# GpSimd's h and u instructions in four pieces, the batch test moved to GpSimd, and masks that wait for a masking three tiles back

## The chip, the cores and the metric

The kernel runs on one core of a Trainium2 chip. The metric is the device time of one execution in microseconds (us). Engines: PE is TensorE, DVE is VectorE, ACT is ScalarE, POOL is GpSimd, SP issues the DMAs.

## The reference

`x` is 8 batches of 1024 rows by 128, `adj` 8 matrices of 1024 x 1024 random integers 0 or 1, `a_0` a vector of 128:

```python
e_k = einsum('bid,bjd->bij', h * a_k[:, 0], h); e_k = leaky_relu(e_k, 0.2)   # k = 0..3, h = x
scores = where(adj == 1, e_0, -9e15)       # then adj == 2, 3, 4 with e_1, e_2, e_3
alpha = softmax(scores, axis=-1)
x = layernorm(x + einsum('bij,bjd->bid', alpha, h), axis=-1)
```

The fast path of the kernel computes with `a_0` alone. A test of every batch (the batch test) looks for rows that this doesn't serve, and a general path, behind a branch at the end, would compute all again. With this data it isn't taken.

## The kernel before

**Tiles and steps.** The work is 64 tiles of 128 rows, 8 tiles (TB) to a batch, and a tile's place in its batch is J = t % 8. Every engine runs the same list of steps, s = 0 to 78: 16 written out, then a loop of two rounds of 16, then the rest. In step s an engine does what it has to do for tile s, s-1, s-2 and so on. There is no clock between the engines: each goes through its own list in order and waits on semaphores.

**A tile.** Scores are symmetric in a batch, so PE computes tile t's columns from J*128 on (L541, three products of high and low parts, u_lo h_hi, u_hi h_lo, u_hi h_hi), and turns the other columns out of earlier tiles (L549). ACT copies the new columns out of PSUM (L733), DVE applies the leaky slope (L812, `leak`). DVE then adds the mask to the old columns (L824, `mask_old`, PSUM and SBUF in) and to the new ones (L835, `mask_new`, two SBUF tensors in, J*128 to 1024; this is called the masking of tile t here, and it signals `masked_ready`). ACT takes the exponential (L741), PE turns the result (L569), ACT copies both halves out (L751), DVE makes the low part of the second half (L903), and PE mixes four tiles as a group of 512 columns (L596 to L604). For tile s-11 DVE adds the residual (L861) and takes statistics (L868, L874).

**GpSimd.** In step s it does, in this order:
- `make_mask(s + 2)` (L364): turns tile s+2's `adj` in place into a mask, 128 x 1024. There is room for 8 tiles of `adj` (RA). SP loads tiles s+8 and s+9 once `masked_ready` has reached s+2 (L306).
- J = 0: `split_high_u` (L371) makes u_hi of the next batch n from hT; J = 1: `split_low_h` (L377) makes h_lo, after ACT's h_hi (L728); J = 4: `split_low_u` makes u_sb (L401) and u_lo (L403). Each is one instruction over 128 x 1024. PE needs them at the next batch's first tile; ACT needs h_lo and u_lo done before it overwrites hT for the batch behind that (`copy_x`, L722, in step J = 6).
- J = 5: `split_x` (L414, L416). Steps 6, 10, 14, ...: `split_late` (L388, L390), parts of one block of 512 columns of a group, which PE's mixing needs three steps later.
- Steps 15, 19, 23, ...: `norm` (L427, L429, a power in L432, then four instructions of 128 x 128 in L443), which waits for the store of the group before it (L319 on SP).

**The batch test.** `check_batch` is DVE's, five instructions of 128 x 8 at the end of step J = 2 (L880 to L888).

Of the kernel before, what the change touches and what calls it, by code (L numbers as in the profile page):

```python
# [34 lines left out]
ALU = mybir.AluOpType  # L35
ACT = mybir.ActivationFunctionType
AX = mybir.AxisListType
F32 = mybir.dt.float32
# [3 lines left out]
P = 128  # L42
SLOPE = 0.2
BIG = 2.0 ** 90
EPS = 1e-5
HALF = 512
PERIOD = 16


def gat_residual_norm(nc, x, adj, a_0, a_1, a_2, a_3, out):  # L50
    B, N, D = x.shape
    TB = N // P
    T = B * TB
    G = HALF // P
    NG = T // G
    BATCHES, GROUPS = PERIOD // TB, PERIOD // G
# [6 lines left out]

    TURN, REST = 2, 11
    MIX, BACK, NORM, STORE = 6, 11, 15, 17
    END = G * (NG - 1) + STORE + 1

    LAST_G = NG - 1
    PAIR = 2 * P
# [6 lines left out]
    with ExitStack() as ctx:  # L76
        def sb(name, shape, dt=F32):
            return ctx.enter_context(nc.sbuf_tensor(name, shape, dt))
# [18 lines left out]
        h_hi = sb("h_hi", [P, 2, N], F32R)  # L97
        h_lo = sb("h_lo", [P, 2, N], F32R)
        u_hi = sb("u_hi", [P, 2, N], F32R)
        u_lo = sb("u_lo", [P, 2, N], F32R)  # L100
        hT = sb("hT", [P, N])
        u_sb = sb("u_sb", [P, N])
# [6 lines left out]
        a_sb = sb("a_sb", [P, 4])  # L109
        minus_half = sb("minus_half", [P, G])  # L110
        negmax = sb("negmax", [P, PERIOD])
        oldmin = sb("oldmin", [P, 2])
        rowsum = sb("rowsum", [P, PERIOD])
# [3 lines left out]
        rstd = sb("rstd", [P, 2, G])  # L117
        negmean = sb("negmean", [P, 2, G])
        lifted = sb("lifted", [P, TB])
        uniform = sb("uniform", [P, TB])  # L120
        uneven = sb("uneven", [P, TB])
        odd = sb("odd", [P, TB])
        warm = sb("warm", [P, 1])
# [23 lines left out]
        u_hi_ready = sem("u_hi_ready")  # L147
        h_lo_ready = sem("h_lo_ready")
# [67 lines left out]
        def due(r, per_period, count):  # L216

            return count if isinstance(r, int) else r * per_period + count
# [14 lines left out]
        def own_turn(eng, r, turns):  # L233

            if not isinstance(r, int):
                eng.sem_inc(turns, 1)
# [115 lines left out]
        def _(pool):  # L352
# [5 lines left out]
            nc.gpsimd.affine_select(out=ident[:], in_=ident[:], compare_op=ALU.not_equal, fill=1.0, base=0,  # L358
                                    pattern=[[-1, P]], channel_multiplier=1).then_inc(consts_ready, 1)

            def make_mask(r, t):
                pool.wait_ge(adj_loaded[t // 2 % (RA // 2)], due(r, 16 * PERIOD // RA, 16 * (t // RA + 1)))
                own_turn(pool, r, pool_turn)
                nc.gpsimd.tensor_scalar(mask[:, t % RA], adj_sb[:, t % RA], -1.0, BIG, ALU.add, ALU.mult) \  # L364
                    .then_inc(mask_ready, 1)

            def split_high_u(r, n):

                pool.wait_ge(hT_ready, due(r, 2 * BATCHES, 2 * n + 2))
                own_turn(pool, r, pool_turn)  # L370
                nc.gpsimd.tensor_scalar(u_hi[:, n % 2], hT[:], a_sb[:, 0:1], 0.0, ALU.mult, ALU.add) \  # L371
                    .then_inc(u_hi_ready, 1)

            def split_low_h(r, n):

                pool.wait_ge(h_hi_ready, due(r, BATCHES, n + 1))
                nc.gpsimd.tensor_tensor(h_lo[:, n % 2], hT[:], h_hi[:, n % 2].bitcast(F32), ALU.subtract) \  # L377
                    .then_inc(h_lo_ready, 1)

            def split_late(r, g):  # L380

# [11 lines left out]
            def split_low_u(r, n):  # L393

                b = n % 2
                pool.wait_ge(u_hi_ready, due(r, BATCHES, n + 1))
                if n >= 2:

                    pool.wait_ge(u_lo_ready, due(r, BATCHES, n))
                own_turn(pool, r, pool_turn)  # L400
                nc.gpsimd.tensor_scalar(u_sb[:], hT[:], a_sb[:, 0:1], 0.0, ALU.mult, ALU.add).then_inc(u_ready, 1)  # L401
                pool.wait_ge(u_ready, due(r, BATCHES, n))
                nc.gpsimd.tensor_tensor(u_lo[:, b], u_sb[:], u_hi[:, b].bitcast(F32), ALU.subtract) \  # L403
                    .then_inc(u_lo_ready, 1)

            def split_x(r, n):

# [11 lines left out]
            def find_rstd(r, g, nth, k):  # L419

                b = g % 2
                pool.wait_ge(moments_ready, due(r, PERIOD, G * g + k.stop))
                if g >= 1:

                    pool.wait_ge(normed_ready, due(r, GROUPS, g if g < LAST_G - 1 else g - 1))
                own_turn(pool, r, pool_turn)
                nc.gpsimd.tensor_scalar(negmean[:, b, k], moments[:, b, k, 0], -1.0, 0.0, ALU.mult, ALU.add) \  # L427
                    .then_inc(norm_step, 1)
                nc.gpsimd.tensor_scalar(rstd[:, b, k], moments[:, b, k, 1], EPS, 1.0, ALU.add, ALU.mult) \  # L429
                    .then_inc(norm_step, 1)  # L430
                pool.wait_ge(norm_step, due(r, 3 * GROUPS, 3 * nth + 2))
                nc.gpsimd.tensor_tensor(rstd[:, b, k], rstd[:, b, k], minus_half[:, k], ALU.pow).then_inc(norm_step, 1)  # L432

            def norm(r, g):
                b = g % 2
                find_rstd(r, g, g, slice(0, G))
                pool.wait_ge(norm_step, due(r, 3 * GROUPS, 3 * g + 3))
                if g >= 1:

                    pool.wait_ge(stored, due(r, 16 * GROUPS, 16 * g))  # L440
                own_turn(pool, r, pool_turn)
                for k in range(G):
                    ins = nc.gpsimd.tensor_scalar(normed[:, 0, k], y[:, b, k], negmean[:, b, k:k + 1],  # L443
                                                  rstd[:, b, k:k + 1], ALU.add, ALU.mult)
                ins.then_inc(normed_ready, 1)
# [12 lines left out]
            def step(r, s):  # L458
                n = s // TB + 1
                if s + 2 < T:  # L460
                    make_mask(r, s + 2)
                if n < B and s % TB == 0:
                    split_high_u(r, n)
                if n < B and s % TB == 1:
                    split_low_h(r, n)
                if s < T and s % TB == 5:
                    split_x(r, s // TB)
                if n < B and s % TB == 4:
                    split_low_u(r, n)
                g, at = divmod(s - MIX, G)  # L470
                if at == 0 and 0 <= g < LAST_G:
                    split_late(r, g)
                if (s - NORM) % G == 0 and s >= NORM and (s - NORM) // G < LAST_G - 1:
                    norm(r, (s - NORM) // G)

            steps(pool, step)

# [329 lines left out]
        def _(dve):  # L807
# [65 lines left out]
                own_turn(dve, r, dve_turn)  # L873
                nc.vector.bn_aggr(moments[:, g % 2, k], stats[:, k]).then_inc(moments_ready, 1)  # L874

            def check_batch(r, n):

                c = n * TB % PERIOD
                most, sums = negmax[:, c:c + TB], rowsum[:, c:c + TB]
                nc.vector.tensor_scalar(lifted[:], most, -BIG / 2, None, ALU.is_lt)  # L880
                nc.vector.tensor_scalar(uniform[:], sums, float(N), None, ALU.is_equal).then_inc(odd_step, 1)
                dve.wait_ge(odd_step, due(r, 4 * BATCHES, 4 * n + 1))
                nc.vector.scalar_tensor_tensor(out=uneven[:], in0=most, scalar=BIG / 2, in1=uniform[:],
                                               op0=ALU.is_gt, op1=ALU.is_gt).then_inc(odd_step, 1)
                dve.wait_ge(odd_step, due(r, 4 * BATCHES, 4 * n + 2))
                nc.vector.tensor_tensor(odd[:], odd[:], lifted[:], ALU.max).then_inc(odd_step, 1)
                dve.wait_ge(odd_step, due(r, 4 * BATCHES, 4 * n + 3))
                nc.vector.tensor_tensor(odd[:], odd[:], uneven[:], ALU.max).then_inc(odd_step, 1)  # L888

            def low_u(b, cols):  # L890
                return nc.vector.scalar_tensor_tensor(out=u_lo[:, b, cols], in0=hT[:, cols], scalar=a_sb[:, 0:1],  # L891
                                                      in1=u_hi[:, b, cols].bitcast(F32), op0=ALU.mult, op1=ALU.subtract)
# [30 lines left out]
            def step(r, s):  # L923

                rest = s - REST if 0 <= s - REST < G * (LAST_G - 1) else None
                if s < T:
                    leak(r, s)
                if rest is not None and rest % G == 0:
                    invert(r, rest // G)
                if rest is not None:  # L930
                    residual(r, rest)
                if s < T:
                    mask_old(r, s)
                if rest is not None:
                    gather_stats(r, rest)
                if s < T:
                    mask_new(r, s)
                if 0 <= s - TURN < T:
                    split_low_probs(r, s - TURN)
                if rest is not None:  # L940
                    find_moments(r, rest)
                if s % TB == 2 and TB < s < T + TB:
                    dve.wait_ge(probs_ready, due(r, PERIOD, s - 2))
                    check_batch(r, s // TB - 1)

            steps(dve, step)

# [26 lines left out]
            norm_last(LAST_G, LAST_G + 1, range(2, G))  # L974

            dve.wait_ge(a_rest_loaded, 48)
            dve.wait_ge(odd_step, 4 * B)
            nc.vector.reduce_max(odd_rows[:], odd[:], AX.X).then_inc(odd_ready, 1)
            dve.wait_ge(counted, 1)
            nc.vector.tensor_copy(verdict[:], aux[0:1, 0:1]).then_inc(verdict_ready, 1)  # L980
# [57 lines left out]
```

## Time and profile before

| | us |
|---|---|
| median of 3 runs | 294.81 (293.73 to 295.84) |
| profiled execution, its own time | 295.01 |
| its span on the core | 292.9 |
| PE busy | 263.1 |
| DVE busy | 251.9 |
| POOL busy | 235.6 |

The profile is of one execution, and the 2.1 us between its own time and its span lie outside of what the trace covers. A busy time counts an instruction from its start to its end; when it is held up after it has started, that is in its duration, not in an idle gap. So a busy time can hold waiting.

### The profile page before, as it was taken

How to read it: one execution, taken by the hardware profiler on the slowest of the kernel's cores; microseconds unless marked ns; L12 is line 12 of the kernel's file. 1: busy time of each engine (PE TensorE's matmuls, PEld its weight loads, DVE VectorE, ACT ScalarE, POOL GpSimd, SP SyncE). 2: the span in 40 equal slices, each digit the busy share in tenths (PEclk: the TensorE clock that was granted, in tenths of full speed). 3: DMA queues.
4: the chain of work that ended last, by engine and by line, in shares of the span. 5: the costliest groups of instructions: out<-in, count | busy, mean ns of one | idle time of the engine just before them, and what ended most of it. 6: DMA issues, size and time to landing. Idle time of an engine off the chain costs nothing.

```text
span 292.9 us, 5564 instructions
## 1 busy us (share of the span) xinstructions
PE 263.1 (90%) x1548; PEld 205.1 (70%) x1548; DVE 251.9 (86%) x632; ACT 206.4 (70%) x362; POOL 235.6 (80%) x256
## 2 busy tenths in 40 slices
PE   7595799989999899897999989898998999999990
PEld 6384587776778577685767757576785778787780
DVE  1749958999699969999699996999789998999775
ACT  3259879767887769675677768767696787878620
POOL 2489976986885989969898898969999999997454
PEclk9989999999999999999999999999999999999997
DMA  5998461744439461583508644194633756130103
GB/s 148 342 355 239 157 223 46 215 143 145 144 107 282 134 228 44 188 281 117 206 0 257 208 179 143 9 313 143 188 135 114 229 169 209 44 97 6 36 2 109
DMA packets 34422, 46.41 MB, mean 158 GB/s; under 512 B 1632, under 2 KB 26208, under 8 KB 34400
## 3 DMA queue, kind: packets, MB, share of 16 engines
q1 hardware_dynamic: 34400, 46.14, 48.8%
q8 instruction: 10, 0.16, 0.2%
q14 instruction: 12, 0.10, 0.1%
HBM read 41.95 MB, written 4.19 MB: 158 GB/s over the span
## 4 chain that ended last, share of the span: by engine, by line
PE 35%; DVE 27%; issue 19%; DMA 8%; ACT 4%; POOL 4%; SPq 1%; DVEq 1%; ACTq 0%; POOLq 0%
PE turned L569 8%; DVE masked L835 7%; PE S L541 7%; PE mix L596 6%; DVE leaky L812 6%; DVE probsT_lo L903 5%; DMA out_dram<-normed 4%; PE S L549 3%; PE turned L518 3%; DMA x_turn<-in_x_dram 3%; DVE masked L824 2%; ACT probs L741 2%; DVE y L861 2%; PE mix L604 2%; PE mix L602 2%
## 5 line engine op out<-in xcount | busy, mean ns | idle before, releaser
L741 ACT ACTIVATE probs<-masked,negmax 128x1024 f32<-128x1024 f32 x64 | 73.8, 1154 | 27.4 <-DVE negmax L835 27.1
L569 PE MATMUL turned<-ident,probs 128*128 128x128 f32 x512 | 78.4, 276 | 11.2 <-DVE probsT_lo L903 9.4
L364 POOL TENSOR_SCALAR adj_sb<-adj_sb 128x1024 f32<-128x1024 int32 x64 | 78.7, 1230 | 10.3 <-DMA adj_sb<-in_adj_dram 5.0
L569 PEld LDWEIGHTS turned<-ident,probs 128*128 128x128 f32 x512 | 58.9, 140 | 36.7 <-DVE probsT_lo L903 19.6
L835 DVE CUSTOM_DVE_ANT_0 masked<-leaky,adj_sb,oldmin 128x896 f32<-128x896 f32 (+6 forms) x56 | 71.9, 1284 | 1.3
L733 ACT COPY leaky<-S 128x1024 f32<-128x1024 f32 (+3 forms) x64 | 41.2, 644 | 26.7 <-PE S L549 16.1
L812 DVE SCALAR_TENSOR_TENSOR leaky<-S,leaky 128x1024 f32<-128x1024 f32 (+3 forms) x64 | 47.0, 734 | 13.2 <-ACT leaky L733 13.1
L903 DVE TENSOR_TENSOR probsT_lo<-turned,probsT_hi 128x512 fp32r<-128x512 f32 x64 | 43.8, 684 | 13.7 <-ACT probsT_hi L751 13.5
L596 PE MATMUL mix<-probsT,x_sb 128*128 128x512 f32 x90 | 44.6, 593 | 0.0
L751 ACT CAST probsT_hi<-turned 128x512 fp32r<-128x512 f32 x64 | 37.9, 592 | 6.7 <-PE turned L569 6.5
L824 DVE CUSTOM_DVE_ANT_0 masked<-S,adj_sb 128x128 f32<-128x128 f32 (+6 forms) x56 | 38.0, 678 | 0.0
L751 ACT COPY probsT<-turned 128x512 f32<-128x512 f32 x64 | 36.9, 576 | 0.2 <-PE turned L569 0.2
L549 PE MATMUL S<-ident,leaky 128*128 128x128 f32 x224 | 34.1, 273 | 0.9 <-DVE leaky L812 0.9
L443 POOL TENSOR_SCALAR normed<-y,negmean,rstd 128x128 f32<-128x128 f32 x56 | 26.8, 490 | 10.0 <-DMA out_dram<-normed 8.2
L541 PE MATMUL S<-h_hi,u_lo 128*128 128x512 f32 (+3 forms) x96 | 33.4, 402 | 0.8 <-DVE u_lo L891 0.6
L602 PE MATMUL mix<-probsT_hi,x_lo 128*128 128x512 f32 x60 | 30.2, 503 | 0.0
L549 PEld LDWEIGHTS S<-ident,leaky 128*128 128x128 f32 x224 | 26.7, 140 | 3.9 <-DVE leaky L812 1.4
L541 PE MATMUL S<-h_lo,u_hi 128*128 128x512 f32 (+3 forms) x96 | 28.5, 352 | 0.5 <-DVE h_lo L918 0.5
L541 PE MATMUL S<-h_hi,u_hi 128*128 128x512 f32 (+3 forms) x96 | 28.3, 350 | 0.0
L604 PE MATMUL mix<-probsT_hi,x_hi 128*128 128x512 f32 x60 | 23.7, 396 | 0.0
L603 PE MATMUL mix<-probsT_lo,x_hi 128*128 128x512 f32 x60 | 23.5, 391 | 0.0
L861 DVE SCALAR_TENSOR_TENSOR y<-aux,rinv,x_sb 128x128 f32<-128x128 f32 x60 | 20.2, 341 | 1.1 <-PE aux L632 0.2
(80 smaller groups left out, 434.0 us busy)
## 6 DMA issues: line engine op xcount, KB each, us to landing
adj_sb<-in_adj_dram SPq DMA_DIRECT2D x32, 1024.0 KB, 5.1
x_sb<-in_x_dram SPq DMA_DIRECT2D x8, 512.0 KB, 7.0
out_dram<-normed SPq DMA_DIRECT2D x15, 256.0 KB, 5.4
x_turn<-in_x_dram SPq DMA_DIRECT2D x7, 512.0 KB, 6.2
x_turn<-in_x_dram SPq DMA_DIRECT2D x2, 256.0 KB, 3.1
out_dram<-normed SPq DMA_DIRECT2D x2, 128.0 KB, 2.1
a_sb<-in_L_gnn_a_dram SPq DMA_DIRECT2D x4, 0.5 KB, 6.1
```

Of the source, the lines that this page charges most:

```text
L364: nc.gpsimd.tensor_scalar(mask[:, t % RA], adj_sb[:, t % RA], -1.0, BIG, ALU.add, ALU.mult) \
L541: mm = nc.tensor.matmul(S[:, slot, c0:c1], u[:, b, rows], h[:, b, c0:c1], start=(n == 0), stop=(n == 2))
L549: mm = nc.tensor.transpose(S[:, slot, K * P:(K + 1) * P], leaky_cols(K, J * P, (J + 1) * P), ident[:])
L569: mm = nc.tensor.transpose(turned[:, half, k * P:(k + 1) * P], probs[:, t % 2, j * P:(j + 1) * P], ident[:])
L596: return nc.tensor.matmul(to, x_sb[:, b, j], probsT[:, g % 2, j, rows], start=(j == 0), stop=False)
L733: nc.scalar.copy(leaky_cols(J, J * P, N), S[:, t % 2, J * P:N]).then_inc(copied, 1)
L741: nc.scalar.activation(probs[:, t % 2], masked[:, t % 2], ACT.Exp, bias=negmax[:, c:c + 1], scale=-1.0, accum_out=rowsum[:, c:c + 1]).then ...
L751: nc.scalar.copy(to[:, g % 2, :, k * P:(k + 1) * P], turned[:, half].rearrange("p (j i) -> p j i", j=G)).then_inc(done, 1)
L812: nc.vector.scalar_tensor_tensor(out=kept, in0=S[:, t % 2, J * P:N], scalar=SLOPE, in1=kept, op0=ALU.mult, op1=ALU.max).then_inc(leaky_rea ...
L824: nc.vector.tensor_tensor_reduce(masked[:, slot, old], S[:, slot, old], mask[:, t % RA, old], -1.0, 3e38, ALU.add, ALU.min, oldmin[:, slot ...
L835: nc.vector.tensor_tensor_reduce(masked[:, slot, new], leaky_cols(J, J * P, N), mask[:, t % RA, new], -1.0, oldmin[:, slot:slot + 1] if J ...
L903: nc.vector.tensor_tensor(probsT_lo[:, g % 2, :, i], turned[:, 1].rearrange("p (j i) -> p j i", j=G), probsT_hi[:, g % 2, :, i].bitcast(F3 ...
```

## The change

The four kinds of h and u instructions on GpSimd are each issued as four instructions of 256 columns, and only the last signals. [...] `make_mask(t)` waits first until the masking of tile t-3 is done. The final wait on `odd_step` counts 6 a batch. In the diff PAIR is 256, `pool` and `dve` are the engines' queues, and of the four kinds u_hi stands for all. The last two conditions are at the end of GpSimd's step and of DVE's.

```diff
+    CHECK = 2
-        uniform = sb("uniform", [P, TB])
+        lowered = sb("lowered", [P, TB])
...
+            pieces = [slice(c, c + PAIR) for c in range(0, N, PAIR)]
             def make_mask(r, t):
+                if t >= 3:
+                    pool.wait_ge(masked_ready, due(r, PERIOD, t - 2))
                 pool.wait_ge(adj_loaded[t // 2 % (RA // 2)], due(r, 16 * PERIOD // RA, 16 * (t // RA + 1)))
...
-                nc.gpsimd.tensor_scalar(u_hi[:, n % 2], hT[:], a_sb[:, 0:1], 0.0, ALU.mult, ALU.add) \
-                    .then_inc(u_hi_ready, 1)
+                for c in pieces:
+                    ins = nc.gpsimd.tensor_scalar(u_hi[:, n % 2, c], hT[:, c], a_sb[:, 0:1], 0.0, ALU.mult, ALU.add)
+                ins.then_inc(u_hi_ready, 1)
...
+            def check_batch(r, n):
+                c = n * TB % PERIOD
+                most, sums = negmax[:, c:c + TB], rowsum[:, c:c + TB]
+                pool.wait_ge(masked_ready, due(r, PERIOD, (n + 1) * TB))
+                pool.wait_ge(probs_ready, due(r, PERIOD, (n + 1) * TB))
+                own_turn(pool, r, pool_turn)
+                nc.gpsimd.tensor_scalar(lifted[:], most, -BIG / 2, 1.0, ALU.is_lt, ALU.mult).then_inc(odd_step, 1)
+                nc.gpsimd.tensor_scalar(lowered[:], most, BIG / 2, 1.0, ALU.is_gt, ALU.mult).then_inc(odd_step, 1)
+                nc.gpsimd.tensor_scalar(uneven[:], sums, float(N), 1.0, ALU.is_lt, ALU.mult).then_inc(odd_step, 1)
+                pool.wait_ge(odd_step, due(r, 6 * BATCHES, 6 * n + 3))
+                nc.gpsimd.tensor_tensor(uneven[:], uneven[:], lowered[:], ALU.mult).then_inc(odd_step, 1)
+                nc.gpsimd.tensor_tensor(odd[:], odd[:], lifted[:], ALU.add).then_inc(odd_step, 1)
+                pool.wait_ge(odd_step, due(r, 6 * BATCHES, 6 * n + 5))
+                nc.gpsimd.tensor_tensor(odd[:], odd[:], uneven[:], ALU.add).then_inc(odd_step, 1)
...
+                if s % TB == CHECK and TB <= s - CHECK <= T:
+                    check_batch(r, s // TB - 1)
...
-                if s % TB == 2 and TB < s < T + TB:
-                    dve.wait_ge(probs_ready, due(r, PERIOD, s - 2))
-                    check_batch(r, s // TB - 1)
...
-            dve.wait_ge(odd_step, 4 * B)
+            dve.wait_ge(odd_step, 6 * B)
```

## Rows read from the trace of the kernel before

**Rows 1.** the page, part 1: busy time, share of the span, instructions

```profile
PE 263.1 (90%) x1548; PEld 205.1 (70%) x1548; DVE 251.9 (86%) x632; ACT 206.4 (70%) x362; POOL 235.6 (80%) x256
```

**Rows 2.** windows: start:end, length, busy of PE PEld DVE ACT POOL, clock

```profile
77.00:109.20 32.20, 31.05 (x186) 23.98 (x185) 29.24 (x77) 25.29 (x46) 25.81 (x27) 1.00 0.53 168
...
145.00:179.20 34.20, 31.76 (x188) 24.44 (x187) 31.37 (x78) 25.74 (x47) 30.09 (x32) 1.00 0.49 165
...
213.80:246.00 32.20, 30.41 (x180) 23.69 (x179) 30.96 (x77) 24.43 (x44) 30.08 (x32) 1.00 0.50 152
```

**Rows 3.** the chain that ended last, 145 to 182 us: start, us

```profile
150.65 0.86 DVE masked L835
...
176.68 1.41 PE S L541 x6
```

**Rows 4.** timeline, 148 to 158 us, GpSimd and VectorE: start, us

```profile
150.54 2.36 POOL L377 TENSOR_TENSOR h_lo<-hT,h_hi 128x1024 fp32r<-128x1024 f32 x1
150.65 3.19 DVE L835 CUSTOM_DVE_ANT_0 masked<-leaky,adj_sb,oldmin 128x896 f32<-128x896 f32 x1
```

**Rows 5.** lines by form, VectorE, 60 to 110 us: busy us, mean ns

```profile
L835 DVE CUSTOM_DVE_ANT_0 masked<-leaky,adj_sb 128x1024 f32<-128x1024 f32 x1 | 1.2, 1205 | 0.0
...
L835 DVE CUSTOM_DVE_ANT_0 masked<-leaky,adj_sb,oldmin 128x128 f32<-128x128 f32 x2 | 0.8, 424 | 0.0
```

**Rows 6.** timeline, VectorE, 155 to 171 us

```profile
158.25 0.31 DVE L880 TENSOR_SCALAR lifted<-negmax 128x8 f32<-128x8 f32 x1
...
159.16 0.83 DVE L812 SCALAR_TENSOR_TENSOR leaky<-S,leaky 128x640 f32<-128x640 f32 x1
...
167.72 1.53 DVE L835 CUSTOM_DVE_ANT_0 masked<-leaky,adj_sb,oldmin 128x384 f32<-128x384 f32 x1
```

**Rows 7.** lines, GpSimd, 93.9 to 249.9 us: busy us, mean ns, idle before

```profile
L364 POOL TENSOR_SCALAR adj_sb<-adj_sb 128x1024 f32<-128x1024 int32 x36 | 44.7, 1241 | 3.1
L443 POOL TENSOR_SCALAR normed<-y,negmean,rstd 128x128 f32<-128x128 f32 x36 | 17.3, 493 | 7.7 <-DMA out_dram<-normed 6.3 <-POOL rstd L432 1.2
...
L390 POOL TENSOR_TENSOR late_lo<-probsT,late_hi 128x512 fp32r<-128x512 f32 x9 | 11.6, 1286 | 0.8
L377 POOL TENSOR_TENSOR h_lo<-hT,h_hi 128x1024 fp32r<-128x1024 f32 x4 | 9.4, 2355 | 0.3
...
L371 POOL TENSOR_SCALAR u_hi<-hT,a_sb 128x1024 fp32r<-128x1024 f32 x4 | 7.9, 1975 | 0.4
...
L427 POOL TENSOR_SCALAR negmean<-moments 128x4 f32<-128x4 f32 x9 | 1.8, 198 | 0.7
```

**Rows 8.** waits of GpSimd, 93.9 to 250 us: us, times, longest

```profile
POOL normed L443 <- DMA out_dram<-normed: 6.3, 3, 2.6
```

**Rows 9.** timeline, GpSimd, 178 to 252 us

```profile
213.53 1.74 POOL L443 TENSOR_SCALAR normed<-y,negmean,rstd 128x128 f32<-128x128 f32 x4 [0.29 <-POOL rstd L432]
...
222.12 1.76 POOL L364 TENSOR_SCALAR adj_sb<-adj_sb 128x1024 f32<-128x1024 int32 x1
...
229.45 2.39 POOL L443 TENSOR_SCALAR normed<-y,negmean,rstd 128x128 f32<-128x128 f32 x4
...
233.06 1.12 POOL L401 TENSOR_SCALAR u_sb<-hT,a_sb 128x1024 f32<-128x1024 f32 x1
...
249.92 2.18 POOL L364 TENSOR_SCALAR adj_sb<-adj_sb 128x1024 f32<-128x1024 int32 x2
```

**Rows 10.** timeline, GpSimd, 40 to 110 us

```profile
46.02 2.75 POOL L377 TENSOR_TENSOR h_lo<-hT,h_hi 128x1024 fp32r<-128x1024 f32 x1 [2.97 <-ACT h_hi L728]
...
93.91 1.05 POOL L364 TENSOR_SCALAR adj_sb<-adj_sb 128x1024 f32<-128x1024 int32 x1
```

**Rows 11.** timeline, VectorE, 240 to 276 us

```profile
254.76 0.41 DVE L824 CUSTOM_DVE_ANT_0 masked<-S,adj_sb 128x256 f32<-128x256 f32 x1
...
255.32 1.50 DVE L835 CUSTOM_DVE_ANT_0 masked<-leaky,adj_sb,oldmin 128x768 f32<-128x768 f32 x1
...
263.42 1.27 DVE L835 CUSTOM_DVE_ANT_0 masked<-leaky,adj_sb,oldmin 128x512 f32<-128x512 f32 x1
```

More of the change, by code:

```diff
@@ L370, in split_high_u @@
                 own_turn(pool, r, pool_turn)
-                nc.gpsimd.tensor_scalar(u_hi[:, n % 2], hT[:], a_sb[:, 0:1], 0.0, ALU.mult, ALU.add) \
-                    .then_inc(u_hi_ready, 1)
+                for c in pieces:
+                    ins = nc.gpsimd.tensor_scalar(u_hi[:, n % 2, c], hT[:, c], a_sb[:, 0:1], 0.0, ALU.mult, ALU.add)
+                ins.then_inc(u_hi_ready, 1)
             def split_low_h(r, n):
                 pool.wait_ge(h_hi_ready, due(r, BATCHES, n + 1))
-                nc.gpsimd.tensor_tensor(h_lo[:, n % 2], hT[:], h_hi[:, n % 2].bitcast(F32), ALU.subtract) \
-                    .then_inc(h_lo_ready, 1)
+                for c in pieces:
+                    ins = nc.gpsimd.tensor_tensor(h_lo[:, n % 2, c], hT[:, c], h_hi[:, n % 2, c].bitcast(F32),
+                                                  ALU.subtract)
+                ins.then_inc(h_lo_ready, 1)
             def split_late(r, g):
@@ L400, in split_low_u @@
                 own_turn(pool, r, pool_turn)
-                nc.gpsimd.tensor_scalar(u_sb[:], hT[:], a_sb[:, 0:1], 0.0, ALU.mult, ALU.add).then_inc(u_ready, 1)
+                for c in pieces:
+                    ins = nc.gpsimd.tensor_scalar(u_sb[:, c], hT[:, c], a_sb[:, 0:1], 0.0, ALU.mult, ALU.add)
+                ins.then_inc(u_ready, 1)
                 pool.wait_ge(u_ready, due(r, BATCHES, n))
-                nc.gpsimd.tensor_tensor(u_lo[:, b], u_sb[:], u_hi[:, b].bitcast(F32), ALU.subtract) \
-                    .then_inc(u_lo_ready, 1)
+                for c in pieces:
+                    ins = nc.gpsimd.tensor_tensor(u_lo[:, b, c], u_sb[:, c], u_hi[:, b, c].bitcast(F32), ALU.subtract)
+                ins.then_inc(u_lo_ready, 1)
             def split_x(r, n):
@@ L874, in find_moments @@
                 nc.vector.bn_aggr(moments[:, g % 2, k], stats[:, k]).then_inc(moments_ready, 1)
[L876 to L888, printed above, removed]
             def low_u(b, cols):
```

## The prediction

> **What bounds the kernel now.** I read the busy times first, then the table of stretches, then the chain, then the timelines of VectorE and GpSimd side by side. The page has PE at 90%, VectorE at 86% and GpSimd at 80% [rows 1]: three engines are near full and the page alone doesn't say which one sets the pace. The stretches of about a batch each do [rows 2]. The third batch takes 32.20 us, the fifth 34.20, with the same work, and PE is 31.05 and 31.76 busy. VectorE goes from 29.24 to 31.37 and GpSimd from 25.81 to 30.09 between them, again with nearly the same instructions. So the instructions themselves got longer. The chain runs through VectorE in the first part of a batch and through PE around its end [rows 3].
>
> What lengthens them is seen where the two timelines are laid together [rows 4]: h_lo runs on GpSimd from 150.54 to 152.90. The masking of 896 columns starts on VectorE at 150.65 and takes 3.19. The rows of the same line at 1205 ns for 1024 columns and 424 for 128 [rows 5] put 896 columns at about 1.1 (0.87 ns a column). It ends at 153.84, 0.94 behind the end of h_lo: it stood still until GpSimd was through and then ran at its own speed. The other way round it is the same. The mask at 222.12 takes 1.76, where two masks from 249.92 on take 2.18 together, 1.05 each [rows 9]: a masking was running. Neither shows as an idle gap.
>
> The Trainium skill, "SBUF — State Buffer", section "SBUF: two separate sides", says that VectorE with two SBUF inputs and GpSimd share a pair of ports that one of them holds for a whole instruction. By that rule, with which these rows agree, shorter GpSimd instructions shorten VectorE's stand, and the change would gain what VectorE loses now. What the rule leaves to be counted is GpSimd's own time, and there the sum below comes out the other way.
>
> The point of the whole prediction is the state of GpSimd. From mask 22 (93.91 [rows 10]) to mask 58 (249.92 [rows 9]), steps 20 to 55, are 156.0 us. In them GpSimd waits for another engine or a transfer for 6.3 us only, three times for the store of the group before [rows 8]. Everything else is its own instructions, some 0.08 us between two, and standing behind maskings. In the seventh batch, where it waits for nothing, the stretch from mask 50 (behind the normalisation at 213.53) to mask 58 is 34.6 us long [rows 9], more than VectorE's 32.2 [rows 2]. GpSimd has no room for more than about 1.4 us a batch (6.3 over 4.5 batches).
>
> **The change part by part.**
>
> 1. *The test leaves VectorE.* From the first of its instructions at 158.25 to the leaky slope of the next tile at 159.16 are 0.91 us [rows 6], on VectorE's path, in each of 8 batches: 7.3 us less on VectorE.
>
> 2. *The pieces on VectorE's side.* The masking behind h_lo stands 2.1 us (3.19 against 1.1) in the four batches in mid kernel. The one behind u_lo takes 1.53 for 384 columns [rows 6] against 0.65, 0.9 over. In pieces it would stand half a piece on the mean: 0.36 of a subtraction, 0.23 of a multiplication (priced under 3). That is up to 1.7 and 0.5 us a batch. What VectorE would gain by 1 and 2 together is about 3 us a batch. Of it PE lets through only 2: its busy time of 31 to 32 us a batch stays, and the third batch, where GpSimd was out of the way, still took 32.2.
>
> 3. *The pieces on GpSimd's side.* The subtractions of 512 and 1024 columns take 1.29 and 2.36 [rows 7, 4]: 2.10 ns a column and 0.21 fixed, so 0.75 for 256. Instructions without a wait between them follow without the gap of 0.08: the four of a normalisation take 1.74 together, 0.435 each at 128 columns [rows 9]. Four pieces of 0.72 are 2.88, 0.53 more than one of 2.36. For the multiplications the row of 1024 columns is 1.12 [rows 9]. The mask, with the same work but no column operand, is 1.04, the normalisation at 128 columns and with two such operands 0.435. A fixed part of 0.26 and 0.84 ns a column meets these rows, which gives 0.46 a piece, 1.85 in all, 0.73 more. Bounds: a straight line between 1.12 at 1024 and 0.435 at 128 gives 0.53 a piece and +1.0. At the other end, if a piece's start is hidden behind the one before it, a piece costs its columns and nothing more: +0. The normalisation speaks against that end, its 128 columns being 0.1 of its 0.435. A batch has two of each: +2.5 us, between 0 and 3.2.
>
> 4. *The test on GpSimd.* No such form is in the trace. The nearest are the two small instructions ahead of the power, 0.20 each [rows 7] and 0.28 from start to start with the gap. Six of them are 1.7, and the two waits for own results come with the same gap, as between the power and its inputs: 1.75 us a batch. The lower bound is 6 x 0.20 = 1.2. The upper takes the power itself, a tensor by tensor operation of 4 columns that lasts 1.01, for each of the three last: 3 x 0.28 + 3 x 1.09 = 4.1. The plain products are nearer to the small ones. The test's data (tiles up to 8k+7) is two steps old when GpSimd comes to it, so it doesn't wait for others. Behind it in GpSimd's queue stands the next mask, and all that follows.
>
> 5. *The wait of a mask.* It takes effect only where GpSimd is ahead. Behind it in the queue stand u, h, the late block and the normalisation. Later than mid kernel it costs nothing: the mask at 222.12 already stood for the masking of tile 49 for 0.72 [rows 9] and now waits for that same masking. In steps 4 to 17 GpSimd ran up to two steps ahead, which ends. But up to step 20 it also waited 9.4 us in five places for h_hi, moments and a store (the first is 2.97 [rows 10]), which take up both this and the additions of two batches. So I leave mask 22 at 93.9, and allow 1 us either way. SP's queue is not reordered: loads of `adj` hang on maskings, stores on normalisations, both just later with their sources.
>
> 6. *Standing behind maskings.* Over the 156 us GpSimd's masks have 36 x (1.241 - 1.045) = 7.1, u_hi 4 x (1.975 - 1.12) = 3.4 [rows 7], the rest about 2.9: 13.4 in all, 3.0 a batch. In the batch without waits it is 4.6 (masks 1.7, u_hi 0.85, the normalisations 0.65 in the row at 229.45 [rows 9] and 1.0 in the next, u_lo 0.4). A GpSimd that never idles is hit by each masking. I take 3.2 a batch, +1.0 in all, between -6.7 (half of them gone, as masks now start behind one) and +7.2 (4.6 in every batch).
>
> **The sum.** Steps 20 to 55 have 9 multiplications, 9 subtractions and 4 tests: 9 x 0.73 + 9 x 0.53 + 4 x 1.75 = 18.4. The waits for stores go, less a gap each: -6.0. With +1.0 that makes mask 58 13.4 us later. What is late next: before, mask 58 ended at 250.97 and VectorE took it at 254.76 [rows 9, 11], a slack of 3.8. So VectorE is 9.6 us late at tile 58. From there GpSimd has no more h and u, and VectorE runs at its own pace, less the test (0.9) and less the stands at 255.32 (1.50 against 0.98) and 263.42 (1.27 against 0.76) [rows 11], of which I give it the greater part: -2.0. The end is 7.6 us later. 295.0 + 7.6 = 302.6 for an execution like the profiled one, which lies 0.2 over the median: 302.4.
>
> The gain of 2 us a batch on VectorE doesn't appear in it, since VectorE is no longer what the others wait for. It turns into idle time ahead of masked or behind ACT's copies of hT, which may not start before u_lo is done.
>
> **The rivals.**
>
> *The pieces overlap (faster).* If a piece's start lies behind the one before it, the 11.4 us of the pieces vanish and the time is 302.4 - 11.4 = 291.0. GpSimd still sets the pace, by the test alone. The mechanism decides at the point where the additions of steps 20 to 55 fall under 10.8 us (18.4 - 7.6); under that the kernel gets faster. For it: the four normalisations start 0.43 apart at 0.447 each, so they overlap by 0.02. Against: by no more than that. Chance 0.15. The Trainium skill, "GPSIMD Engine Reference", section "2.1 Instruction dispatch", has the cores start an instruction as soon as each has done its share of the one before; it would speak for this rival, and the overlap of 0.02 shows how little of it this trace bears out.
>
> *GpSimd stands less (no change).* If the mask's wait and the finer pieces halve what GpSimd loses to maskings, -6.7 in place of +1.0 gives 294.7. For it: pieces let the two engines alternate. Against: a masking's columns have to run at some time, and a GpSimd without idle time is never out of their way. Chance 0.17.
>
> *The test is dear (slower still).* Small products at the price of the power: 4 x 2.35 = +9.4, 311.8. Chance 0.05.
>
> *The pieces don't let go.* If GpSimd keeps the port from piece to piece, the masking behind h_lo stands 2.9 in place of 2.4 and nothing of part 2 happens. With GpSimd setting the pace it costs about 1 us more, 303.4. Against it: the normalisation of 2.39 at 229.45 [rows 9] holds a masking within its four pieces. Chance 0.03.
>
> **How the numbers follow.** The forecast has 0.60, with 297.8 to 309 as its own range. The others hold 0.15, 0.17, 0.05 and 0.03. A range of 290 to 310 leaves out the dear test and a part of the faster case. A measurement of this kernel tells about 1% (3 us) from no change. Faster by that: 0.17; within it: 0.17; slower: 0.66.
>
> **What the profile after would show.** GpSimd busy over 260 us in place of 235.6, its waits for the store nearly gone, mask 58 ending near 264. Pieces of 0.72 to 0.75 and 0.46. Tests of 1.75 us. The masking of 896 columns at 1.1 to 1.8 in place of 3.19. New waits of VectorE's masked for GpSimd's adj_sb and of ACT's hT for u_lo. VectorE busy down by 15 us while its idle time grows by more. It is wrong if GpSimd still shows waits of over 1 us a batch in the middle: then its instructions cost less than I say, and VectorE's gain comes through.

## The result, and the profile after

| | before | after |
|---|---|---|
| median of 4 runs, us | 295.14 (293.73 to 295.84) | 310.82 (309.87 to 312.32) |
| ratio, 95% interval | | 1.054 (1.048 to 1.061) |
| profiled execution: own time, span | 295.01, 292.9 | 310.0, 307.9 |
| mask 22 starts (GpSimd) | 93.91 | 95.09 |
| mask 58 starts (GpSimd) | 249.92 | 264.68 |
| leaky slope of tile 58 starts (VectorE) | 253.66 | 268.42 |

The change costs 5.4%. Executions of the kernel before fall into two groups in the later rounds, near 291 and near 294.5 us, so a difference of 1% or less is weak, and rows of one execution carry up to 3 us of it. The busy times of the page after answer to [rows 1]:

```profile
PE 266.9 (87%) x1548; PEld 214.1 (70%) x1548; DVE 228.9 (74%) x592; ACT 204.9 (67%) x362; POOL 266.5 (87%) x388
```

GpSimd has gone up by 31 us and VectorE down by 23, and in the end VectorE's relief is not in the time. The stretches of a batch, in the columns of [rows 2]: length, busy of PE, PEld, VectorE, ACT and GpSimd, TensorE's clock.

```profile
149.40:187.00 37.60, 32.75 (x188) 26.26 (x187) 27.51 (x73) 25.46 (x46) 34.74 (x50) 0.95 0.47 149
224.80:261.30 36.50, 31.61 (x180) 25.10 (x179) 28.25 (x72) 24.24 (x44) 34.13 (x50) 0.95 0.46 159
261.30:288.00 26.70, 26.70 (x164) 21.55 (x163) 25.79 (x69) 21.78 (x40) 23.65 (x34) 1.00 0.14 40
```

The fifth batch takes 37.6 us where it took 34.2, VectorE is busy for 27.5 of it and idle for ten; the seventh takes 36.5 in place of 32.2. In the last, where GpSimd makes no h and u, PE is busy from end to end (26.70 of 26.70). GpSimd's ledger for masks 22 to 58, as in [rows 7]:

```profile
L370 POOL TENSOR_SCALAR adj_sb<-adj_sb 128x1024 f32<-128x1024 int32 x36 | 40.0, 1112 | 3.1
L471 POOL TENSOR_SCALAR normed<-y,negmean,rstd 128x128 f32<-128x128 f32 x37 | 18.4, 511 | 2.3 <-POOL rstd L444 2.1
L385 POOL TENSOR_TENSOR h_lo<-hT,h_hi 128x256 fp32r<-128x256 f32 x16 | 14.1, 910 | 0.3
L415 POOL TENSOR_TENSOR u_lo<-u_sb,u_hi 128x256 fp32r<-128x256 f32 x20 | 13.8, 723 | 0.4
...
L378 POOL TENSOR_SCALAR u_hi<-hT,a_sb 128x256 fp32r<-128x256 f32 x16 | 10.8, 686 | 0.4
L411 POOL TENSOR_SCALAR u_sb<-hT,a_sb 128x256 f32<-128x256 f32 x20 | 10.4, 539 | 0.5
...
L453 POOL TENSOR_SCALAR lifted<-negmax 128x8 f32<-128x8 f32 x4 | 3.3, 820 | 0.0
```

Its waits in the same stretch, which had 6.3 us for stores in [rows 8], are down to the short gap behind the power (1.2 us of it before):

```profile
POOL normed L471 <- POOL rstd L444: 2.1, 7, 0.3
```

Where the others wait for GpSimd, in the same stretch (engine and line waiting, released by: us, times, longest):

```profile
ACT hT L752 <- POOL u_lo L415: 21.7, 4, 6.6
PE turned L599 <- ACT hT L752: 20.1, 4, 6.2
...
DVE masked L854 <- POOL adj_sb L370: 5.6, 4, 2.8
...
PE mix L632 <- POOL x_lo L428: 4.7, 1, 4.7
```

ACT may not overwrite hT before u_lo is done, PE waits for ACT behind it, and VectorE for PE's next results. ACT waited for u_lo nowhere in this stretch before. That chain is how a full GpSimd slows everyone, and it does so once a batch. This is how much later than before VectorE starts the leaky slope of a tile (a difference below zero is earlier):

| tile | 22 | 24 | 30 | 32 | 38 | 40 | 46 | 48 | 54 | 56 | 58 |
|---|---|---|---|---|---|---|---|---|---|---|---|
| later by, us | -6.2 | 2.5 | -2.0 | 4.4 | 1.2 | 7.9 | 4.1 | 11.0 | 8.1 | 15.3 | 14.8 |

after_again shows the same within 1.5 us. Inside a batch VectorE wins 2.9 to 4.5 us. Around each batch's start it loses 6.4 to 8.6, four times behind hT and the last time (tile 56) behind x_lo and a mask. So its relief does come through in a batch, and is lost again where the others wait for GpSimd.

What the pieces were to bring did come. This is the timeline of both engines in the second batch, which answers to [rows 4]; GpSimd's four pieces are merged into one row:

```profile
46.15 3.66 POOL L385 TENSOR_TENSOR h_lo<-hT,h_hi 128x256 fp32r<-128x256 f32 x4
46.29 1.55 DVE L865 CUSTOM_DVE_ANT_0 masked<-leaky,adj_sb,oldmin 128x896 f32<-128x896 f32 x1
```

The masking of 896 columns starts 0.14 us behind the start of the first piece, as it did 0.11 behind the whole h_lo of [rows 4] (fifth batch), and takes 1.55 where that one took 3.19: it gets in behind the first piece. The second piece stands in its turn; it takes 1.58, the other three 0.72 to 0.74. h_lo is 3.66 long, where it was 2.75 in this batch before. The same view in the fifth batch, and the test:

```profile
155.01 1.46 DVE L865 CUSTOM_DVE_ANT_0 masked<-leaky,adj_sb,oldmin 128x896 f32<-128x896 f32 x1
...
155.62 3.53 POOL L385 TENSOR_TENSOR h_lo<-hT,h_hi 128x256 fp32r<-128x256 f32 x4
...
162.91 0.82 POOL L453 TENSOR_SCALAR lifted<-negmax 128x8 f32<-128x8 f32 x1
...
163.70 0.25 POOL L454 TENSOR_SCALAR lowered<-negmax 128x8 f32<-128x8 f32 x1
...
164.80 0.20 POOL L460 TENSOR_TENSOR odd<-odd,uneven 128x8 f32<-128x8 f32 x1
```

Here the masking comes first, and it is h_lo's first piece that stands (1.45 of the 3.53 for the four), so this batch shows VectorE's gain but not the way in between two pieces. The test begins at 162.91 with an instruction of 0.82 that stands behind a masking, and is over at 165.0: 2.1 us with that stand, 1.5 without it.

### The profile page after: what moved, and what is told of

Its sections match the earlier page's. It is cut to its first block, busy times and chain, and to the rows that moved or that the text cites. A ratio compares the mean times of both kernels' runs of the same rounds, so it can differ in the third digit from the quotient of the medians.

```text
span 307.9 us, 5707 instructions
## 1 busy us (share of the span) xinstructions
PE 266.9 (87%) x1548; PEld 214.1 (70%) x1548; DVE 228.9 (74%) x592; ACT 204.9 (67%) x362; POOL 266.5 (87%) x388
## 4 chain that ended last, share of the span: by engine, by line
POOL 40%; PE 32%; issue 14%; ACT 5%; DVE 4%; DMA 3%; POOLq 1%; ACTq 0%; SPq 0%; DVEq 0%
POOL adj_sb L370 10%; PE turned L599 8%; PE S L571 7%; PE mix L626 5%; POOL normed L471 5%; POOL h_lo L385 4%; POOL rstd L444 4%; POOL u_lo L415 4%; POOL u_sb L411 3%; PE S L579 3%; DMA x_turn<-in_x_dram 3%; POOL u_hi L378 2%; ACT probs L771 2%; PE mix L632 2%; PE mix L634 2%
## 5 line engine op out<-in xcount | busy, mean ns | idle before, releaser
L599 PE MATMUL turned<-ident,probs 128*128 128x128 f32 x512 | 79.8, 280 | 24.5 <-ACT hT L752 20.1
L599 PEld LDWEIGHTS turned<-ident,probs 128*128 128x128 f32 x512 | 62.2, 144 | 46.1 <-ACT hT L752 27.1
L370 POOL TENSOR_SCALAR adj_sb<-adj_sb 128x1024 f32<-128x1024 int32 x64 | 70.2, 1097 | 11.6 <-DMA adj_sb<-in_adj_dram 4.7
L865 DVE CUSTOM_DVE_ANT_0 masked<-leaky,adj_sb,oldmin 128x896 f32<-128x896 f32 (+6 forms) x56 | 53.0, 946 | 1.4
L579 PE MATMUL S<-ident,leaky 128*128 128x128 f32 x224 | 37.1, 291 | 0.7 <-DVE leaky L842 0.7
L579 PEld LDWEIGHTS S<-ident,leaky 128*128 128x128 f32 x224 | 29.1, 150 | 3.7 <-DVE leaky L842 1.2
L752 ACT COPY hT<-turned 128x512 f32<-128x512 f32 x16 | 9.3, 587 | 33.2 <-POOL u_lo L415 21.7
L471 POOL TENSOR_SCALAR normed<-y,negmean,rstd 128x128 f32<-128x128 f32 x56 | 28.1, 516 | 3.1 <-POOL rstd L444 2.4
L385 POOL TENSOR_TENSOR h_lo<-hT,h_hi 128x256 fp32r<-128x256 f32 x28 | 25.5, 940 | 0.6
```

The costliest lines, as they stand in the source:

```text
L579: mm = nc.tensor.transpose(S[:, slot, K * P:(K + 1) * P], leaky_cols(K, J * P, (J + 1) * P), ident[:])
L599: mm = nc.tensor.transpose(turned[:, half, k * P:(k + 1) * P], probs[:, t % 2, j * P:(j + 1) * P], ident[:])
L865: nc.vector.tensor_tensor_reduce(masked[:, slot, new], leaky_cols(J, J * P, N), mask[:, t % RA, new], -1.0, oldmin[:, slot:slot + 1] if J ...
```

## The experiments

Every kernel was timed in turns with the kernel before, whose median moved between 293.8 and 294.4 in these rounds. Ratios with their intervals are against it.

**Each part alone, and the whole without one part.** In each kernel a part of the diff above is applied as it stands, to the kernel before. For `pieces_only`:

```diff
+            pieces = [slice(c, c + PAIR) for c in range(0, N, PAIR)]
...
-                nc.gpsimd.tensor_scalar(u_hi[:, n % 2], hT[:], ...).then_inc(u_hi_ready, 1)
+                for c in pieces:
+                    ins = nc.gpsimd.tensor_scalar(u_hi[:, n % 2, c], hT[:, c], ...)
+                ins.then_inc(u_hi_ready, 1)
```

> The kernel before with only the h and u instructions of GpSimd in pieces of 256. Ledger theory (GpSimd's own instruction time sets the pace once its spare waits are gone): steps 20 to 55 get 11.6 us of instructions and lose about 5.4 us of waits for stores, some 2 to 3 us more of standing behind maskings; masks 22 to 58 take 164 in place of 156, and the time is 302 to 304. Rival, VectorE theory (the shorter stands of VectorE come through, and the loss of the whole change comes from the test or the wait): VectorE gains about 2 us a batch, 288 to 292.

`test_only` has the moved `check_batch` (six instructions of 128 x 8 on GpSimd at the end of step J = 2) and the 6 in the last wait, nothing else:

> The kernel before with only the batch test moved to GpSimd. Ledger theory: 4 tests of 1.4 to 2.1 us in steps 20 to 55 are 5.5 to 8.5 us, about what the waits for stores (6 us) give up; masks 22 to 58 take 156 to 159, VectorE gives back 0.9 us a batch but only where it is the bound: 294 to 297, no change. VectorE theory: 0.9 us off its path in each batch, 288 to 290.

`wait_only`:

```diff
+                if t >= 3:
+                    pool.wait_ge(masked_ready, due(r, PERIOD, t - 2))
```

> The kernel before with only the wait of a mask for the masking of three tiles back. Ledger theory: it adds no instruction and only replaces blocked time in steps 20 to 55; GpSimd loses its lead of steps 4 to 17, at most 1 us: 294.5 to 296.5. Rival (the wait is what costs): GpSimd idles in each batch and then is late with u_lo, 300 or more.

`test_wait` has these two lines and the test:

> The whole change without the pieces (test on GpSimd and the wait). Ledger theory: as the test alone plus at most 1 us, 295 to 298. If the parts need one another (the wait makes the test dear, or the reverse), 300 or more. VectorE theory: 288 to 291.

`pieces_test` is the whole change without these two lines:

> The whole change without the wait (pieces and test). Ledger theory: the wait is worth nothing, 309 to 311, as the whole change at 310.8. Rival (the wait costs): 305 or less. Third way (the wait helps, since masks collide less with maskings): 312 or more.

`after_again` is the whole change, unedited:

> The whole change once more, as the yardstick for the runs beside it: 310 to 312.

| kernel | median, us | ratio (interval) | masks 22 to 58, us |
|---|---|---|---|
| before | 294.0 | | 156.0 |
| wait_only | 295.56 | 1.009 (1.003 to 1.015) | 158.0 |
| test_only | 295.66 | 1.005 (1.000 to 1.010) | 158.7 |
| test_wait | 296.21 | 1.013 (1.008 to 1.018) | 159.8 |
| pieces_only | 298.94 | 1.018 (1.008 to 1.029) | 162.2 |
| pieces_test | 311.25 | 1.059 (1.052 to 1.066) | 169.7 |
| after_again | 310.97 | 1.060 (1.054 to 1.066) | 169.0 |

The test alone costs nothing that the measurement tells: it fills the time in which GpSimd waited for stores. The wait costs nothing where GpSimd is full (pieces_test against after_again) and about 1% alone. The pieces alone cost 1.8%, and with 298.94 they stay 3 us under the 302 to 304 expected; mask 22 starts 1.9 us early there, and the stretch to mask 58 is 1.8 shorter than expected. Parts and whole don't add up: test 0.5% and pieces 1.8% make 5.9% together. There is one store of idle time (5.4 us of waits that can go), and either part may spend it once. The stretches from mask 22 to 58 bear that out: 2.7 and 6.2 us longer for the parts, and with the 5.4 that makes 14.3, beside 13.7 for pieces_test (its 311.25 is 0.3 over the 309 to 311 expected). In `pieces_only` ACT waits for u_lo 8.7 us between 92 and 250, against 21.7 between 95 and 264.6 in the whole change:

```profile
ACT hT L730 <- POOL u_lo L411: 8.7, 4, 3.6
```

**Two pieces in place of four.** `pieces_512` is `pieces_only` with `range(0, N, HALF)` and `slice(c, c + HALF)`.

> The kernel before with h and u in two pieces of 512 in place of four of 256, no other change. Ledger theory: a third of the added starts (multiplications +0.25, subtractions +0.18 each time, 9 of each in steps 20 to 55: 3.9 us against spare waits of 5.4), while VectorE's stand behind h_lo shrinks from 2.1 to about 1: 291 to 295. Rival (any piece costs): 298 or more.

Measured: 293.61, ratio 1.001 (0.997 to 1.006), masks 22 to 58 in 158.2. As expected. A third of the added starts (one more for each instruction in place of three) fits into GpSimd's idle time.

**Where the lateness reaches the end.** `x_early`, on the whole change:

```diff
-                if s < T and s % TB == 5:
+                if s < T and s % TB == 5 and s != T - 11:
                     split_x(r, s // TB)
+                if s == T - 12:
+                    split_x(r, s // TB)
                 if n < B and s % TB == 4:
                     split_low_u(r, n)
```

> The whole change, with the split of x of the seventh batch moved ahead of its u_sb and u_lo (GpSimd's step 52 in place of 53). In the whole change PE waits 4.7 us in step 55 for x_lo, and starts again at half its clock. Theory: the lateness of GpSimd reached the end of the kernel there, by x_lo, and not by mask 58, for which the forecast allowed 3.8 us. Then x_lo ready before PE asks for it lets the first tile of the last batch start 2.5 to 3 us earlier (what is next are u_lo and mask 55, both 2.4 us later): 307.5 to 308.5. Rival (masks or u_lo carry the lateness anyway): no change, 310 to 312.

Measured: 307.35 (306.36 to 307.61), ratio 1.046 (1.041 to 1.051), beside 310.97 (309.31 to 312.91) for the whole change in the same rounds, just under the 307.5 to 308.5 expected. What it undoes is in the timeline of the whole change, step 55, GpSimd, VectorE and PE (start, us):

```profile
249.40 2.78 POOL L415 TENSOR_TENSOR u_lo<-u_sb,u_hi 128x256 fp32r<-128x256 f32 x4
...
252.26 1.04 POOL L370 TENSOR_SCALAR adj_sb<-adj_sb 128x1024 f32<-128x1024 int32 x1
253.34 1.09 DVE L854 CUSTOM_DVE_ANT_0 masked<-S,adj_sb 128x896 f32<-128x896 f32 x1 [2.82 <-POOL adj_sb L370]
...
254.20 1.53 POOL L428 TENSOR_TENSOR x_lo<-x_sb,x_hi 128x640 fp32r<-128x640 f32 x1
...
255.82 1.04 POOL L370 TENSOR_SCALAR adj_sb<-adj_sb 128x1024 f32<-128x1024 int32 x1
...
255.88 0.47 PE L632 MATMUL mix<-probsT_hi,x_lo 128*128 128x512 f32 x1 [4.72 <-POOL x_lo L428]
...
256.75 1.06 PE L599 MATMUL turned<-ident,probs 128*128 128x128 f32 x4
...
257.46 1.20 PE L571 MATMUL S<-h_hi,u_lo 128*128 128x512 f32 x2
...
261.31 1.23 DVE L842 SCALAR_TENSOR_TENSOR leaky<-S,leaky 128x1024 f32<-128x1024 f32 x1 [2.07 <-ACT leaky L763]
```

Two things of GpSimd are late at once. Mask 55 holds VectorE 2.82 us and x_lo holds PE 4.72. The four transposes at 256.75 then take 1.06, where four take 0.60 at full clock; the stretches show why (the last three numbers of a row begin with the granted clock):

```profile
252.00:256.00 4.00, 0.12 (x1) 0.15 (x2) 2.55 (x5) 0.00 (x0) 3.66 (x5) 1.00 0.00 0
256.50:260.00 3.50, 3.50 (x12) 2.80 (x11) 0.78 (x2) 0.59 (x1) 3.25 (x4) 0.51 0.77 279
260.50:264.00 3.50, 3.50 (x23) 3.02 (x22) 2.56 (x4) 3.03 (x6) 3.30 (x6) 1.00 0.01 6
```

After some 4.7 us without work (251.15 to 255.88) the clock granted to TensorE is 0.51 from 256.5 to 260, the lower of its levels (1.2 of 2.4 GHz), just while it has the scores of tile 56 to compute, and VectorE begins tile 56 at 261.31, 15.25 us later than before (246.06). With x_lo moved up PE goes on at 251.07 and doesn't fall to the lower level there. Then mask 55 is what VectorE waits for, 4.39 us at 256.15, and tile 56 begins at 258.71, 2.6 us earlier than in the whole change:

```profile
248.59 1.55 POOL L428 TENSOR_TENSOR x_lo<-x_sb,x_hi 128x640 fp32r<-128x640 f32 x1
...
251.07 0.79 PE L634 MATMUL mix<-probsT_hi,x_lo 128*128 128x512 f32 x1
...
252.22 2.77 POOL L415 TENSOR_TENSOR u_lo<-u_sb,u_hi 128x256 fp32r<-128x256 f32 x4
...
256.15 1.09 DVE L856 CUSTOM_DVE_ANT_0 masked<-S,adj_sb 128x896 f32<-128x896 f32 x1 [4.39 <-POOL adj_sb L370]
```

**A kernel in which GpSimd has room.** In `u_dve`, on the kernel before, VectorE makes u_lo. The lines taken out are in GpSimd's step, those put in at the end of VectorE's:

```diff
-                if n < B and s % TB == 4:
-                    split_low_u(r, n)
...
+                n = s // TB + 1
+                if n < B and s % TB == 4:
+                    dve.wait_ge(u_hi_ready, due(r, BATCHES, n + 1))
+                    own_turn(dve, r, dve_turn)
+                    low_u(n % 2, slice(0, N)).then_inc(u_lo_ready, 1)
```

> The kernel before with u_lo made by VectorE in one instruction from hT, a_0 and u_hi (step J = 4), so that GpSimd's u_sb and u_lo go (3.6 us a batch less). It is the ground for the next run: GpSimd gets room. VectorE gets 1.2 us a batch and loses the stand of 0.9 behind u_lo. Ledger theory: GpSimd is no bound, VectorE and PE are as before: 292 to 297. Rival (GpSimd bounds already in the kernel before): 290 or less.

> As the run before it, and h_lo and u_hi in pieces of 256 on GpSimd (+1.3 us a batch, where it now has over 5 us of room). Ledger theory: the pieces pay once GpSimd has room; VectorE's stand behind h_lo falls from 2.1 us to under 0.7, PE lets 0.5 to 1.2 us of it through in a batch: 3 to 7 us under the run before it. Rival (the pieces bring nothing to VectorE's side in any case): the same time.

`hu_on_dve` adds to `u_dve` a `tensor_tensor` for h_lo at the end of VectorE's step J = 1, and `hu_dve_test` adds the test on GpSimd to that.

> The kernel before with both h_lo and u_lo made by VectorE; GpSimd keeps u_hi. GpSimd has 6 us a batch less, VectorE 2.4 more, and the stands of 2.1 and 0.9 go. VectorE nets -0.5 us a batch, PE stays at 31 to 32: 288 to 293. If it is over 296, VectorE's own added time weighs more than the stands.

> As the run before it, and the batch test on GpSimd, where 1.4 to 2.1 us a batch now have room. Ledger theory: here VectorE's 0.9 us a batch do come through, since GpSimd isn't the bound: 3 to 6 us under the run before it, 284 to 289, the fastest of all. Rival (the test is neutral as it was alone, 295.7): the same as the run before it.

`u_dve_test` is `u_dve` with the test on GpSimd, `u_dve_change` is `u_dve` with all that is left of the change: the test, the wait, and the pieces of h_lo and u_hi (GpSimd has no u_sb and u_lo to cut).

> u_lo made by VectorE and the batch test on GpSimd, which has 3.6 us a batch less than before and gets 1.4 to 2.1. Ledger theory: GpSimd keeps room, so VectorE's 0.9 us a batch come through, as they did where h_lo was on VectorE too (302.6 to 294.9, 7.7 us): 284 to 288. Rival (PE is the bound at 288 to 291 and nothing more comes): 289 to 292.

> The whole change of this case (pieces of h_lo and u_hi, test on GpSimd, wait of the masks), with u_lo made by VectorE, so that GpSimd has 3.6 us less a batch and the whole change's 4 less the part for u_lo (1.3). Ledger theory: the same change that cost 16 us costs nothing or gains where GpSimd has room: 284 to 290, as u_dve_test or at most 2 us over it. Rival (the change costs by something else than GpSimd's time): 295 or more.

> The yardstick for the two runs beside it: u_lo made by VectorE, nothing else changed: 290 to 293.

| kernel | median, us | ratio (interval) |
|---|---|---|
| u_dve | 291.46 | 0.991 (0.986 to 0.997) |
| u_dve_pieces | 290.47 | 0.988 (0.982 to 0.994) |
| hu_on_dve | 302.62 | 1.032 (1.027 to 1.038) |
| hu_dve_test | 294.89 | 1.006 (1.002 to 1.010) |
| u_dve_again | 290.26 | 0.989 (0.982 to 0.995) |
| u_dve_test | 284.41 | 0.969 (0.963 to 0.974) |
| u_dve_change | 286.53 | 0.979 (0.972 to 0.986) |

This shows the cause. The change that costs 5.4 to 6.0% where GpSimd is full doesn't cost anything where GpSimd has 3.6 us a batch less to do: 286.53 beside 290.26 (the intervals of the two ratios still touch, so a gain from it is not shown). It is about two thirds of the change by GpSimd's time, as the pieces of u_sb and u_lo are gone. Between 92 and 250 us GpSimd waits 19.3 us in u_dve_again and 2.1 in u_dve_change: the added time went into its idle time, and masks 22 to 58 take 147.9 and 147.7. The second number is a warning too. An engine without waits need not set the pace; in the whole change it does, as the others' waits for it show (32 us in the list further up, where PE and VectorE wait 11.0 for it in u_dve_change).

The test's move gains 5.9 us on u_dve, of the 7.3 that VectorE is rid of, and nothing on the kernel before. The 7.7 between hu_on_dve and hu_dve_test are not a price of the test: the profiled execution of hu_on_dve has one gap of 5.3 us on VectorE, ahead of the leaky slope of tile 32 (152.52), where the second round of the loop begins. The profile shows nothing that it waited for, and no other profiled run has it. Its cause is open, and so is whether every execution of hu_on_dve has it.

`u_dve_test` is the fastest of all, 3.1% under the kernel before. In its middle PE is busy for 150.69 of 155 us, so little is left to gain beside PE:

```profile
95.00:250.00 155.00, 150.69 (x893) 117.57 (x892) 142.86 (x355) 122.27 (x216) 142.82 (x172) 1.00 0.52 167
```

Several expectations missed. u_dve came out at 291.46 where 292 to 297 was expected, hu_dve_test at 294.89 and not at 284 to 289 (it was 7.7 under hu_on_dve, where 3 to 6 was expected), and the pieces on u_dve brought 1 us and not 3 to 7, within the spread. The rows of h_lo, whole in u_dve and in pieces in u_dve_pieces (busy, mean ns), say a part of why:

```profile
L377 POOL TENSOR_TENSOR h_lo<-hT,h_hi 128x1024 fp32r<-128x1024 f32 x7 | 21.6, 3091 | 4.7 <-ACT h_hi L726 4.5
```

```profile
L381 POOL TENSOR_TENSOR h_lo<-hT,h_hi 128x256 fp32r<-128x256 f32 x28 | 25.8, 953 | 2.7 <-ACT h_hi L731 2.2
```

Whole, h_lo takes 3.09 in place of 2.36. GpSimd comes to it at another time and stands behind VectorE's maskings, which costs nothing where GpSimd has room. VectorE's own stand is mostly gone already: the masking of 896 columns takes 1.7 to 2.0 in the middle of u_dve, against 3.2 before and 1.3 to 1.4 with the pieces. And hu_on_dve was to be faster and is 3.2% slower. Its h_lo on VectorE can be as long as on GpSimd, since it stands behind GpSimd itself:

```profile
51.46 2.32 DVE L890 TENSOR_TENSOR h_lo<-hT,h_hi 128x1024 fp32r<-128x1024 f32 x1
```

A part it loses early: in the second batch there was no stand behind h_lo to give back, and from the leaky slope of tile 9 to that of tile 10 are 3.63 us before and 5.43 here. VectorE is 4.7 us late at tile 22, 3.5 at tile 30, and 7.5 at tile 32, behind the gap of 5.3; at tile 56 it is 7.0, and the span is 6.7 longer. So 4.0 of the 6.7 come with that gap, and the 3.2% are not shown to be the price of h_lo on VectorE.

## Why the forecast was right in its way and short in its size

**GpSimd sets the pace: right, and shown.** The likeliest case was that GpSimd is full after the change, and its waits for the store go; they are gone. What is left of the change on a GpSimd with room costs nothing (u_dve_change). The rivals fell. "The pieces overlap": four pieces of u_lo take 2.78, so a piece overlaps the one before it by 0.04. "GpSimd stands less": masks 22 to 58 are 13.6 us longer. "The pieces don't let go": the masking at 46.29 got in behind the first. "The test is dear": it takes 1.5 to 1.6 without its stand, not 4.1; that its 311.8 lies nearest to the 310.8 measured is luck.

**The ledger of steps 20 to 55: 13.4 forecast, 13.6 measured.** That the sum came out so close is in part luck, as its terms were off both ways. A piece of a multiplication takes 0.47 where nothing is in its way (u_sb's mean of 0.54 holds stands), 0.46 forecast, and a piece of a subtraction 0.72, as forecast. With the small overlap four of them take 1.84 and 2.78 in place of 1.12 and 2.36 whole. A test takes 1.6 with the gap to the next mask, 1.75 forecast. So 9 x 0.72 + 9 x 0.42 + 4 x 1.6 = 16.7, where 18.4 was forecast. The waits give back 5.4 and not 6.0 (0.9 us came back as gaps behind the power). The rest, 2.3, are more stands, where 1.0 was forecast: the test's first instruction stands 0.57 each time and the pieces of h_lo 3.0 in all, the masks less than before (mean 1.112 against 1.241 in [rows 7]).

**Mask 22: off by 1.2.** It started at 95.09, not 93.9; 1 us was allowed. VectorE was 6.2 us earlier than before at tile 22 all the same, and later from tile 24 on.

**The slack at mask 58: the step that failed.** The forecast followed the lateness to one product, mask 58, found 3.8 us between it and its use [rows 9, 11], and took them off. After, the leaky slope of tile 58 is 3.7 us behind the start of mask 58, as before: nothing was used up. The lateness had come over to PE and VectorE before, at tiles 55 and 56, by mask 55 and by x_lo, both of which stand in GpSimd's queue behind its longest step (mask 54, u_sb, u_lo), and by the half clock on top. Until then slack did hide lateness: mask 54 starts 14.3 us later than before, and the leaky slope of tile 54 only 8.1. Two tiles on it is 15.3. x_early, with nothing changed but x_lo's place there, takes 3.6 us back (310.97 to 307.35). I had listed x_lo among what GpSimd makes and never asked when it was due. The trace of the kernel before has the answer:

```profile
239.41 1.55 POOL L416 TENSOR_TENSOR x_lo<-x_sb,x_hi 128x640 fp32r<-128x640 f32 x1
...
241.88 0.80 PE L602 MATMUL mix<-probsT_hi,x_lo 128*128 128x512 f32 x1
```

x_lo was done at 240.96 and PE took it at 241.88, a slack of 0.9 and not of 3.8. After, x_lo starts 14.8 us later (254.20) and PE's product with it 14.0 later (255.88), so nearly all of GpSimd's lateness passes here. The stretch at half clock comes on top and makes it 15.3.

**The tail: -2.0 forecast, -0.1 measured.** From the leaky slope of tile 58 to that of tile 63 are 17.65 us before and 17.5 after, though VectorE is rid of a test there. The forecast took this stretch for VectorE's, and this is its second step that failed. The stretch in the kernel before (first) and after (second), columns as above:

```profile
253.60:271.30 17.70, 17.70 (x114) 14.18 (x113) 17.56 (x53) 13.83 (x27) 14.44 (x17) 1.00 0.16 46
```

```profile
268.40:286.00 17.60, 17.60 (x113) 14.32 (x112) 16.87 (x49) 13.67 (x27) 16.20 (x23) 1.00 0.16 46
```

PE is busy for all of it both times, beside a VectorE that is nearly full (17.56) and no more so after (16.87). In the other kernels with the test on GpSimd this stretch takes 16.8 to 17.5 (17.3 in test_only), so the test's move is worth at most 0.8 there. So 1.2 + 13.6 + 0.0 and not 13.4 - 3.8 - 2.0: with 0.2 for the rest that is the 15.0 by which the span grew (307.9 - 292.9). The measured median lies 8 us above the forecast and just over the top of the range. The range was set by doubts about prices, whose sum was right within 0.2 us, and hardly by the doubt whether slack and tail were read right.

**VectorE's side: right in the end.** 4 us a batch less busy (31.4 to 27.5 in the fifth), and none of it in the time. It did show inside a batch (2.9 to 4.5 us, more than the 2 that the forecast let PE pass), and was lost at the next batch's start. The masking of 896 columns takes 1.46 and 1.55. The Trainium skill ("SBUF — State Buffer", section "SBUF: two separate sides") says that the shared ports are held for a whole instruction. The trace agrees down to the piece: at 46.29 the masking comes in behind the first piece, and the second then stands until the masking is done.

## What to carry to other kernels

Cutting an engine's instructions so that another one waits less pays only if the engine that is cut has idle time; look for its real waits in the trace, not at its busy share (80% here, and nearly full). That it has no waits doesn't yet mean that it sets the pace; ask who waits for it. When an engine becomes late, follow every product of its queue to its user, the last ones before a change of stage above all, and give slack away only at the first that is due. And before a relief of one engine is counted in a stretch, look whether another never idles in it: PE's 17.70 of 17.70 was to be seen before, beside VectorE's 17.56.

## What the runs showed of the hardware

- Two changes that each draw on the same idle time of GpSimd cost 0.5% and 1.8% alone and 5.9% together.
- Small instructions on GpSimd (128 x 8): 0.20 us for a sum or a product, 0.25 for a comparison with a product; the power of 128 x 4 takes 1.01.
- An idle stretch of 4.7 us on TensorE was followed by a stretch of 3.5 us at 0.51 of its clock, and four transposes took 1.06 in place of 0.60. The third to the seventh batch of the whole change have a granted clock of 0.91 to 0.95, each with one stretch at the lower level at PE's longest wait (4.3 to 6.2 us for hT, 4.7 for x_lo in the seventh).
- A subtraction of 128 x 1024 with both inputs in SBUF took 1.21 on VectorE once, up to 2.32 where it met GpSimd and 1.85 on the mean, against 2.36 on GpSimd alone: moving it to the faster engine saved less than the single numbers say.
